# Output groups among the steps of a latency-bound inverse: twelve ahead, twenty within, single steps left bare

**Profiler page.** The page is one execution under the profiler, slowest core; times in us unless marked ns, Lnnn a source line. Parts: engine busy times, 40 slices in busy tenths (PEclk is TensorE's granted clock), DMA queues, the critical chain, the costliest instruction groups (busy, mean ns, idle before and its releaser), DMA issues.

```text
span 294.1 us, 7472 instructions; the slowest of 8 cores (289.7 to 294.1 us)
## 1 busy us (share of the span) xinstructions
PE 249.8 (85%) x3244; PEld 127.0 (43%) x3244; DVE 158.3 (54%) x235; ACT 124.7 (42%) x130; POOL 103.4 (35%) x266
## 2 busy tenths in 40 slices
PE   0368769999999999999999999999999699999000
PEld 0234454555465555566655653433333344443000
DVE  0017467468558755888888876912333326565100
ACT  2035425444443544344344357424777164545000
POOL 1104484576558556736646637610000000000000
PEclk9999979999999999999999999999999778888655
DMA  6999968556844865554753003334899859999996
GB/s 142 308 306 318 268 194 227 166 173 245 272 134 172 287 203 159 217 181 125 273 168 123 2 2 144 145 159 178 342 360 343 328 228 351 348 349 345 358 348 247
DMA packets 22484, 67.92 MB, mean 231 GB/s; under 512 B 1716, under 2 KB 1844, under 8 KB 18356
## 3 DMA queue, kind: packets, MB, share of 16 engines
q1 hardware_dynamic: 22016, 67.12, 67.2%
q10 hardware_dynamic: 436, 0.34, 0.6%
HBM read 33.89 MB, written 33.55 MB: 229 GB/s over the span
## 4 chain that ended last, share of the span: by engine, by line
PE 84%; DMA 4%; ACT 2%; DVE 1%; issue 1%; ACTq 0%
PE gram_ps L323 24%; PE conv_ps L284 21%; PE conv_ps L373 15%; PE out_ps L373 7%; PE out_ps L296 6%; PE out_ps L305 5%; DMA w0T<-w_t 4%; PE inv_ps L342 2%; ACT r L451 1%; PE inv_ps L353 1%; PE inv_ps L335 0%; PE inv_ps L344 0%; PE inv_ps L351 0%; DVE xs L559 0%; ACT o L458 0%
## 5 line engine op out<-in xcount | busy, mean ns | idle before, releaser
L255 POOL COPY s_quads<-s_all 32x256 f32<-32x256 f32 x256 | 100.8, 394 | 76.0 <-DVE s_all L545 61.8
L284 PE MATMUL conv_ps<-xs,w0T 32*64 32x256 f32 x2048 | 63.8, 396 | 14.2 <-DMA w0T<-w_t 11.9
L538 DVE STREAM_TRANSPOSE turned<-xs 128x1024 f32<-128x1024 f32 x64 | 74.9, 1214 | 0.6 <-PE gram_ps L323 0.6
L323 PE MATMUL gram_ps<-turned 128*64 128x320 f32 x512 | 74.6, 436 | 0.0
L284 PEld LDWEIGHTS conv_ps<-xs,w0T 32*64 32x64 f32 x2048 | 48.8, 138 | 30.8 <-issue 22.2
L323 PEld LDWEIGHTS gram_ps<-turned 128*64 128x64 f32 x512 | 36.3, 137 | 36.7 <-issue 11.0
L373 PE MATMUL conv_ps<-s_all,proj 64*128 64x512 f32 x176 | 49.7, 669 | 0.0
L479 ACT ACTIVATE xs<-conv_ps 128x1024 f32<-128x1024 f32 x33 | 33.5, 1022 | 25.7 <-PE conv_ps L373 25.7
L451 ACT ACTIVATE r<-conv_ps,bn_bias,bn_scale 128x1024 f32<-128x1024 f32 x16 | 19.3, 1203 | 55.0 <-PE conv_ps L284 55.0
L545 DVE TENSOR_TENSOR s_all<-r,s_all 128x1024 f32<-128x1024 f32 x16 | 19.5, 1221 | 37.8 <-ACT s_all L464 37.8
L458 ACT ACTIVATE o<-out_ps,bn_bias,bn_scale 128x1024 f32<-128x1024 f32 x16 | 19.2, 1203 | 21.9 <-PE out_ps L296 21.9
(11 more groups left out here) (61 smaller groups left out, 92.9 us busy)
## 6 DMA issues: line engine op xcount, KB each, us to landing
xs<-x_steps SPq DMA_DIRECT2D x64, 512.0 KB, 7.5
out_steps<-xs SPq DMA_DIRECT2D x32, 1024.0 KB, 9.1
w0T<-w_t ACTq DMA_DIRECT2D x1, 256.0 KB
w<-w_t ACTq DMA_DIRECT2D x2, 32.0 KB, 10.0
vecs<-vec_cols ACTq DMA_DIRECT2D x1, 7.5 KB, 11.0
```

What stands on the lines that cost most here:

```text
L255: nc.gpsimd.tensor_copy(s_quads[i * SIDE:(i + 1) * SIDE, t % 2, c, k], s_all[held, t, i * HALF:(i + 1) * HALF]).then_inc(s_placed, 1)
L284: mm = nc.tensor.matmul(conv_ps[c * K:(c + 1) * K, i, t % 2 * HALF:(t % 2 + 1) * HALF], w0T[own, k, ct], xs[own, t % X_SLOTS, ct, k, c * H ...
L323: mm = nc.tensor.matmul(gram_ps[c * K:(c + 1) * K, 0:GW], turned[:, t % 2, m, C:GW], turned[:, t % 2, m, :], start=(first and q == 0), sto ...
L538: nc.vector.transpose(turned[:, t % 2, own, 0:C].rearrange("p m (j b) -> p m j b", b=SIDE), xs[:, t % X_SLOTS].rearrange("p ct k (m a) -> ...
```

**Starting point.**

| | before |
|---|---|
| three runs, us | 293.74, 321.15, 295.1 |
| the profiled execution, us | 295.86 |
| its span on the slowest core (the eight: 289.7 to 294.1), us | 294.1 |
| PE busy | 249.8 us, 85% |
| DVE busy | 158.3 us, 54% |
| ACT busy | 124.7 us, 42% |
| HBM read, written | 33.89 MB, 33.55 MB |
| mean granted TensorE clock, slowest core | 0.93 |

**Computes.**

```python
r   = bn_lrelu(conv1x1(x, w0, b0))            # 256 -> 64 channels
o   = bn_lrelu(conv1x1(r, w1, b1))
o   = bn_lrelu(conv1x1(o, w2, b2))
V   = (o + r).reshape(b, K, hw)
V   = V / (1e-6 + sum(abs(V), axis=2))
mat = einsum('bkn,bjn->bkj', V, V)            # 64 x 64 per image
proj = einsum('bkj,bjn->bkn', inv(mat), V)
pf  = einsum('bkn,bcn->bkc', proj, x)
out = einsum('bkn,bkc->bcn', V, pf)
```

**Modification.** Only the order of TensorE's instructions changes. Twelve groups instead of ten stand ahead of the second inverse: one more directly after the last `conv2`, and two in succession behind the last product of step T-2. Within the inverse, 20 groups instead of 19 follow its steps; the seven without a group are no longer steps 19 to 26 in one run with the last, but numbers 5, 9, 13, 17, 20, 23 and 26. No group of the first image is left behind the inverse.

```diff
-EARLY = 10
-AMID = 19
+EARLY = 12
+BARE = (5, 9, 13, 17, 20, 23, 26)
+AMID = len(INVERSE) - len(BARE)
@@
             output(3)
             conv2(T - 1)
+            output(4)
             gram_of(T - 3, range(0, 4))
-            output(4)
+            output(5)
             gram_of(T - 3, range(4, 8))
-            output(5)
+            output(6)
             gram_of(T - 2, range(0, 4))
-            output(6)
+            output(7)
             gram_of(T - 2, range(4, 8))
-            output(7)
+            output(8)
+            output(9)
             gram_of(T - 1, range(0, 4))
-            output(8)
+            output(10)
             gram_of(T - 1, range(4, 8))
-            output(9)
+            output(11)
+            amid = EARLY
             for n in range(len(INVERSE)):
                 inverse(1, n)
-                if n < AMID:
-                    output(EARLY + n)
+                if n not in BARE:
+                    output(amid)
+                    amid += 1
             for n in range(EARLY + AMID, GROUPS):
                 output(n)
```

**Forecast.** Stores were taken to bound the end: store 16 ready near 241.5 us, 16 stores in 47.8 us to 289.3, plus 2.3 us, gives 291.6 against 294.1. Predicted time 292.6 us, range 290.0 to 296.5.

**Outcome.** Change in run time: -0.49%.

The changed kernel takes 293.4 us (median of 17 runs) beside 294.6 us of the kernel before (17 runs, same chip). The ratio is 0.9951, with a 95% interval of 0.9934 to 0.9967: 1.4 us faster (0.49% of 294.6; interval 1.0 to 1.9). The ratio leaves out executions in which one die ran slower than the other; the medians do not.

The account below looks back on a forecast made before the run.

Parts of the forecast that it names:

- The end is set by stores: After the last copy out of PSUM starts at 272.16 us, the store queue drains for 20 us at 351 GB/s.
- Time is won only where the queue stands empty: Gains come only before the inverse (share 0.25) and around 238 us (share 0.66); a store takes 2.99 us.
- Two groups ahead start the inverse 2.1 us later: 2.1 us of groups go ahead of the inverse, which begins near 205.2 instead of 203.1.
- Bare steps: Within the inverse, bare steps take about 0.75 us, so three groups pass in 4.7 us, 3.1 us a store.
- from the start of the inverse to the first store of the second image: Inverse begins near 205.2, group 32 starts near 238.2, and store 16 is ready near 241.5 us.
- the idle times of single bare steps would pull the clock down inside the inverse: Inside the inverse, seven slowed groups make store 16 6.7 us later, kernel 299 us; slower by over 2%: 0.05.

**Why the prediction was right in its outcome, and too large in its gain.**

The forecast was 292.6 us in place of 295.1, within 2% of before. Measured: 293.4 in place of 294.6, ratio 0.9951 (0.9934 to 0.9967). The direction and the range held, and 2.5 us of gain were forecast where 1.4 came.

- **The end is set by stores.** It said that the last copy out of PSUM is long over when the queue runs dry. Held: after the change the stretch from 265 to 285 us moves 351 to 355 GB/s with TensorE busy for 1.86 us of it. With products of no use put into the waits of the old order, so that only the clock changed, TensorE needed 2.7 us less up to the second image, and the kernel gained 1.0.
- **Time is won only where the queue stands empty.** Held in part. Counted from the first store, one core's queue stands empty for 15.0 us before and 15.6 after the change (means, holes of over 0.15 us), so it is not idle time as such that shrank. What counts is how much is left when the queue runs empty for the last time: 17 or 18 stores 60.4 us after the first store before, 16 stores at 62.5 us after.
- **Two groups ahead start the inverse 2.1 us later.** Held: from the first store's issue to the first product of the inverse it is 23.0 us before and 24.9 after on the slowest core, 1.9 more.
- **Bare steps, the steps of the inverse that no output group follows, at 0.75 us.** Single ones took 0.57 us (215.44 to 216.01), one of them 0.92 (228.71 to 229.63, a round whose second product must wait for VectorE too); near enough.
- **The step that failed is a term that was too small: from the start of the inverse to the first store of the second image.** The forecast had 33.0 us from the first product of the inverse to group 32, the first of the second image (205.2 to 238.2), which leaves 0.2 us for TensorE's wait behind the last step, and 3.3 us more until store 16, which holds groups 32 and 33. Measured: 33.9 us (203.78 to 237.65), with that wait at 1.49 us, and 3.7 us more until the queue, empty since 240.2 us, moves bytes again at 241.3. The two make 1.3 us, about what is missing from the gain. Group 32 came at 237.65 us in the profile nevertheless, because this execution was 1.2 us ahead of the other at its first store already. Set against each one's first store, group 32 stands at 59.1 us before and 58.8 after: the slowest core gained 0.3 us on TensorE, not the 1.0 that 238.2 beside the 239.22 us of before seemed to promise.
- **The clock carries more than the forecast gave it.** It counted the lower clock in one group (2.01 us instead of 1.06) and feared that the idle times of single bare steps would pull the clock down inside the inverse. The opposite happened. In the kernel before, seven waits of 0.30 to 0.41 us lie between the small products of the run of bare steps, and within the run or right behind it the clock fell to 0.50 (the 1.2 GHz level) for 3.4 to 6.8 us on every core; on the slowest it read 0.53 between 231 and 238 us. With the steps left bare one at a time, waits of 0.30 to 0.65 us with groups between them and one of 1.49 us at the end, it stays at 1.00. The Trainium skill, "TensorE: Matmul & The Clock Gate", section "What's actually happening", says that a clock gate is set by how busy the engine has lately been. The trace agrees: with a product of no use in each of those waits, and the order of before untouched, the clock stayed at 1.00 behind the run, and the kernel took 0.9965 of before (0.9944 to 0.9987). With the groups of the change in place but the steps bare in one run, so that the clock falls again, it took 0.9969 (0.9947 to 0.9990); with both, 0.9901 (0.9874 to 0.9928).

**Main cause of the measured outcome.** The change is 1.4 us faster because its bare steps stand singly among groups, so that TensorE's clock no longer falls behind the inverse, and the stores that set the end reach the queue sooner. With this alone, and the ten groups ahead of the inverse as before, the kernel took 0.9946 of before (0.9924 to 0.9967, in another session than the change), which is the whole gain; with the old order and only the clock held it took 0.9965 (0.9944 to 0.9987), so the clock is 1.0 of it, and what single steps add lies within the intervals. The two further groups ahead of the inverse brought nothing in this setting: 0.9951 with them, 0.9946 without. With the bare steps in one run they are worth 0.9 us while the clock falls and 1.9 us while it is held, 2.9 us with the clock's own part. In the profiles one core had moved 17.5 MB instead of 17.2 by 64.5 us after its first store; at the 353 GB/s of the last stage that is 0.9 us of the 1.5 by which the stretch from the first store to the end shrank.

**What stays open.** Twelve groups ahead with the clock held took 0.9951 with single bare steps and 0.9901 with one run, measured in different sessions: 1.5 us. From the start of the inverse to its project step single steps take 31.8 us and the one run 31.0, but that is not where the lead arises: in both the queue stands empty for the last time at about the same moment after the first store (62.5 and 62.9 us) with 16 stores left, and these take 48.5 us in one and 47.3 in the other. Why is not shown; whether it depends on when the other cores store was not tried. Nor is it shown why the two groups ahead gain nothing between single bare steps.

**What to carry to other kernels.**

When the end of a kernel is a full store queue, price a change of order by the stores that are left when the queue is empty for the last time, and count from the first store of each execution: the two profiles differed here by 1.2 us at a point that comes ahead of everything changed. Expect an error of about a microsecond even so, as sixteen last stores took 47.3 us in one kernel and 48.5 in another. A run of small dependent products costs more than its own waits, as the work behind it starts at the lower clock; a few useless products in waits that are there anyway can be the cheapest cure. Price what covering work leaves behind when it is moved away from the end of a dependent chain: the wait that no group covered any more took 1.49 us where 0.2 had been allowed. And take a change apart: of the two things moved here, one alone gave the whole gain.

**What the runs showed of the hardware.**

The rate at which stores go depends on how full the queue is. Of the stretch 225 to 245 us, in 40 slices of 0.5 us, share and rate on the slowest core, after the change:

```profile
DMA  9897899890079999006979740989990015989799
GB/s 426 360 475 311 361 442 442 344 492 33 0 295 492 410 377 492 33 0 262 475 311 524 328 197 0 508 360 442 377 410 0 0 33 246 410 344 475 295 508 393
```

and with the twelve groups and one run, where the queue is full until 237 us:

```profile
DMA  9999999999999999999999999996210001000979
GB/s 344 360 328 360 311 360 344 377 328 360 361 360 344 360 360 344 344 328 311 377 328 328 361 360 377 442 426 279 98 66 0 0 0 33 0 0 0 508 328 475
```

A full queue gives about 350 GB/s. Single stores with gaps between them go faster: over 205 to 235 us the change moved 327 GB/s at a share of 0.79, which is 414 GB/s while the engines were busy. So holes of half a microsecond between stores cost less than their length. The Trainium skill, "HBM Reference", section "Specifications (TRN2)", states about 358 GB/s for a core while its neighbour on the same HBM streams too, and about 425 GB/s for a core alone. The 350 and the 414 lie near the two figures, though single slices of half a microsecond read up to 528; that the neighbour is the reason was not tried here.

The granted clock has a level of 0.81 besides those of 1.00 and 0.50. After the change, 245 to 265 us, core 3 and then core 4:

```profile
245.00:265.00 20.00, 20.00 (x80) 10.06 (x78) 11.99 (x10) 9.36 (x10) 0.00 (x0) 0.81 1.01 347
```

```profile
245.00:265.00 20.00, 19.07 (x90) 9.02 (x88) 13.29 (x11) 10.23 (x10) 0.00 (x0) 1.00 1.02 353
```

Cores 0 to 3 read 0.81 or 0.82 and cores 4 to 7 0.98 to 1.00 in that window; before the change all eight came to 0.81 between 240 and 243 us. The groups go by in 1.05 us at 0.81 and 0.86 us at 1.00, and the end does not notice, as the stores set it. The Trainium skill, "TensorE: Matmul & The Clock Gate", section "Seeing it yourself", names a peak-current limit of 13/16 (0.81) for a whole die once three of its cores run dense matmuls. The traces agree in the level, but not in the rest: with ten groups ahead and single bare steps cores 4 and 5 alone stood at 0.81 from 242 us on while cores 6 and 7 of the same die stayed at 1.00, and in the change all eight cores had TensorE busy for 39.8 to 40 of the 40 us from 165 to 205 us at 1.00. What sets the level off is not shown.
